# Two heads' value matmuls as 64-column tiles, with their sums by ones columns

### What is the reference?

```python
scores = jnp.einsum('bihd,bjhd->bhij', q, k) / scale     # 16 heads of 64
attn = jax.nn.softmax(scores, axis=-1)
out = jnp.einsum('bhij,bjhd->bihd', attn, v)
out = out.reshape(b, n, N_HEAD * D_V)
return out @ fco_w + fco_b
```

### What was edited?

The two heads of a pair write one bank, the first on partitions 0 to 63, the second on 64 to 127, by two matmuls whose weights are 64 columns wide and stand in different column tiles of TensorE. Two further matmuls with 64 columns of ones as weights put the sums of both heads into a second bank, each sum on all 64 partitions of its head. VectorE then takes one reciprocal of 128x512 and one multiply per pair. The copies, the bf16 split, the broadcast matmuls and the DMAs are gone. The values keep their layout, with the columns of ones unread.

```diff
         def pe_pv(pe, A, s, psb_off):
...
             if kc == 0 and p >= 2:
-                pe.wait_ge(A.nd, 10 * p - 10)
+                pe.wait_ge(A.nd, 2 * p - 2)
             vb = P_VAR + kc * VSTR + 132 * c
-            pe.matmul(obank(p, 0)[0:65, 0:512], POOL[:, vb:vb + 65], pool(psb),
-                      start=(kc == 0), stop=(kc == KC - 1))
-            pe.matmul(obank(p, 1)[0:65, 0:512], POOL[:, vb + 66:vb + 131],
-                      pool(psb + 512), start=(kc == 0),
-                      stop=(kc == KC - 1)).then_inc(A.pv, 1)
-
-        def pe_norm_bcast(pe, A, p, i):
...
-            pe.matmul(obank(p, i // 2)[0:64, 0:512], ones_b[row:row + 1, 0:64],
-                      hilo[:, (i % 2) * 512:(i % 2) * 512 + 512], start=(i % 2 == 0),
-                      stop=(i % 2 == 1)).then_inc(A.fl, 1)
+            o, sm = obank(p, 0), obank(p, 1)
+            first, last = kc == 0, kc == KC - 1
+            pe.matmul(o[0:64, :], POOL[:, vb:vb + 64], pool(psb), start=first,
+                      stop=last, tile_position=(0, 0))
+            pe.matmul(o[64:128, :], POOL[:, vb + 66:vb + 130], pool(psb + 512),
+                      start=first, stop=last, tile_position=(0, 64))
+            pe.matmul(sm[0:64, :], ones_b[:, 0:64], pool(psb), start=first,
+                      stop=last, tile_position=(0, 0))
+            pe.matmul(sm[64:128, :], ones_b[:, 0:64], pool(psb + 512), start=first,
+                      stop=last, tile_position=(0, 64)).then_inc(A.pv, 1)
...
-                    if 9 <= kc <= 12 and p:
-                        pe_norm_bcast(pe, A, p - 1, kc - 9)
...
-        def dve_pairs(dve, A, qq, raw_off, bnc_off):
+        def dve_pairs(dve, A, qq):
             for p in range(8 * qq, 8 * qq + 8):
...
+                oc = (p % 8) * T + (p // 8) * QW
+                rec = PF[:, (p % 2) * 512:(p % 2) * 512 + 512]
                 dve.wait_ge(A.pv, 16 * p + 16)
...
+                dve.reciprocal(rec, obank(p, 1)).then_inc(A.nd, 1)
+                dve.wait_ge(A.nd, 2 * p + 1)
+                dve.tensor_mul(BIG1[:, oc:oc + QW], rec, obank(p, 0)).then_inc(A.nd, 1)
...
         def pe_proj(pe, A, rot_off):
             pe.wait_ge(A.e, NSTEP)
             pe.wait_ge(A.nd, V_NORM)
-            pe.wait_ge(A.ob, 16 * NPAIR * NTS)
```

More of the change, by code:

```diff
@@ L163, in __init__ @@
                 self.nd = sem("norm_dve_" + tag)
-                self.fl = sem("norm_mm_" + tag)
-                self.sd = sem("sums_moved_" + tag)
-                self.ob = sem("o_moved_" + tag)
                 self.pw = [sem("projw%d_%s" % (i, tag)) for i in range(2)]
@@ L190, in build @@
         FF = {1: FfnSems("f1"), 2: FfnSems("f2")}
-        V_NORM = 10 * NPAIR * NTS
+        V_NORM = 2 * NPAIR * NTS
         def ln_psum(i):
@@ L358, in act_qnorm @@
             if g:
-                act.wait_ge(A.nd, 10 * 15)
+                act.wait_ge(A.nd, 2 * 15)
             for k in range(16):
@@ L395, in obank @@
             return (PS_D, PS_E)[h][:, 0:512]
-        def raw_of(p, raw_off):
-            return POOL[0:64, raw_off + (p % 2) * 512:raw_off + (p % 2) * 512 + 512]
         def pe_scores(pe, A, s):
@@ L452, in pe_pairs @@
                 pe_pv(pe, A, 16 * p + 15, psb_off)
-            if qq == 3:
-                for i in range(4):
-                    pe_norm_bcast(pe, A, 31, i)
         def act_pairs(act, A, qq, psb_off):
@@ L479, in dve_pairs @@
             for p in range(8 * qq, 8 * qq + 8):
-                if p:
-                    dve_norm_mul(dve, A, p - 1, raw_off, bnc_off)
-                n = 10 * p
+                oc = (p % 8) * T + (p // 8) * QW
+                rec = PF[:, (p % 2) * 512:(p % 2) * 512 + 512]
                 dve.wait_ge(A.pv, 16 * p + 16)
[L484 to L520, removed]
+                dve.reciprocal(rec, obank(p, 1)).then_inc(A.nd, 1)
@@ L749, in sp_program @@
                              xT[c * 128:(c + 1) * 128, :]).then_inc(s_x[c], 16)
-            sp_pairs(sp, AT["a"], OA_BNC)
-            sp_pairs(sp, AT["b"], OB_BNC)
             sp_store(sp, FF[2])
@@ L845, in pe_program @@
                 if g:
-                    pe.wait_ge(A.nd, 10 * 15 + 8)
+                    pe.wait_ge(A.nd, 2 * 16)
                 pe_qnorm(pe, A, g, OA_SQ)
@@ L980, in dve_program @@
                 dve_qnorm(dve, A, g)
-                dve_pairs(dve, A, 2 * g, OA_XSQ, OA_BNC)
-                dve_pairs(dve, A, 2 * g + 1, OA_XSQ, OA_BNC)
+                dve_pairs(dve, A, 2 * g)
+                dve_pairs(dve, A, 2 * g + 1)
             dve_proj(dve, A, 24)
@@ L1005, in dve_program @@
                 dve_qnorm(dve, A, g)
-                dve_pairs(dve, A, 2 * g, OB_XSQ, OB_BNC)
-                dve_pairs(dve, A, 2 * g + 1, OB_XSQ, OB_BNC)
+                dve_pairs(dve, A, 2 * g)
+                dve_pairs(dve, A, 2 * g + 1)
             dve_proj(dve, A, 32)
```

### Where does the old version spend its time?

The page is one execution under the profiler, slowest core; times in us unless marked ns, Lnnn a source line. Parts: engine busy times, 40 slices in busy tenths (PEclk is TensorE's granted clock), DMA queues, the critical chain, the costliest instruction groups (busy, mean ns, idle before and its releaser), DMA issues.

```text
span 3249.6 us, 33097 instructions; the slowest of 8 cores (3230.6 to 3249.6 us)
## 1 busy us (share of the span) xinstructions
PE 2596.7 (80%) x10664; PEld 910.5 (28%) x10664; DVE 1070.7 (33%) x1554; ACT 1584.7 (49%) x1816; POOL 64.6 (2%) x122
## 2 busy tenths in 40 slices
PE   5567888788873799998848878887888773989989
PEld 1111222122221344343313322222222221434334
DVE  4543444444423021120243334444444431112110
ACT  2248999899910303202212259993999601231310
POOL 0000000000000000000000000000000000000000
PEclk9657999799986999999969989998999896999999
DMA  4000000000016624324001110001000028442531
GB/s 117 0 5 3 5 4 4 3 4 5 4 18 102 114 39 86 59 46 78 1 13 27 22 25 5 4 4 28 4 4 5 8 33 146 87 88 55 108 75 49
DMA packets 36257, 120.96 MB, mean 37 GB/s; under 512 B 7936, under 2 KB 12032, under 8 KB 26880
## 3 DMA queue, kind: packets, MB, share of 16 engines
q0 software_dynamic: 20832, 97.53, 17.7%
q1 hardware_dynamic: 12384, 12.93, 1.4%
q10 hardware_dynamic: 2880, 8.39, 0.7%
HBM read 203.50 MB, written 8.39 MB: 65 GB/s over the span
## 4 chain that ended last, share of the span: by engine, by line
PE 60%; ACT 15%; DVE 9%; DMA 6%; issue 6%; another core or an unknown queue 3%; ACTq 0%; DVEq 0%; SPq 0%; POOLq 0%; POOL 0%
ACT POOL L465 13%; PE PS_A L612 6%; PE PS_A L406 5%; PE PS_B L612 5%; DMA POOL<-w_h 5%; PE PS_C L419 3%; PE PS_A L624 3%; PE PS_E L624 3%; PE PS_B L624 3%; PE PS_D L624 3%; PE PS_D L419 3%; PE PS_C L421 2%; PE PS_E L421 2%; PE PS_A L870 2%
## 5 line engine op out<-in xcount | busy, mean ns | idle before, releaser
L465 ACT ACTIVATE POOL<-PS_A,ebias 128x1024 bf16<-128x1024 f32 x512 | 571.2, 1116 | 73.4 <-PE PS_A L408 24.1
L465 ACT ACTIVATE POOL<-PS_B,ebias 128x1024 bf16<-128x1024 f32 x512 | 571.2, 1116 | 20.7 <-PE PS_C L421 7.9
L612 PE MATMUL PS_A<-BIG,POOL 128*128 128x512 bf16 x1024 | 258.1, 398 | 168.2 <-DMA POOL<-w_h 150.7
L658 ACT ACTIVATE BIG<-PS_A,bcols 128x512 bf16<-128x512 f32 x128 | 88.2, 689 | 544.8 <-PE PS_A L612 544.7
L406 PE MATMUL PS_A<-BIG,POOL 64*128 64x512 bf16 x512 | 195.3, 381 | 102.9 <-ACT POOL L465 98.5
L612 PE MATMUL PS_B<-BIG,POOL 128*128 128x512 bf16 x1024 | 247.1, 385 | 0.0
L406 PE MATMUL PS_B<-BIG,POOL 64*128 64x512 bf16 x512 | 195.2, 381 | 61.7 <-ACT POOL L465 57.4
L495 DVE RECIPROCAL PF<-SCR 33x512 f32<-33x512 f32 x64 | 214.1, 3345 | 72.1 <-DMA SCR<-PF 72.1
L419 PE MATMUL PS_D<-POOL 128*65 128x512 bf16 x512 | 206.9, 404 | 6.1 <-ACT POOL L465 6.1
L419 PE MATMUL PS_C<-POOL 128*65 128x512 bf16 x512 | 211.3, 413 | 0.0
L408 PE MATMUL PS_A<-BIG,POOL 64*128 64x512 bf16 x512 | 200.6, 392 | 0.0
(11 more groups left out here) (169 smaller groups left out, 3181.2 us busy)
## 6 DMA issues: line engine op xcount, KB each, us to landing
POOL<-w_h POOLq DMA_DIRECT2D x64, 1024.0 KB, 8.8
POOL<-w_h POOLq DMA_DIRECT2D x2, 8192.0 KB, 57.6
X<-xT SPq DMA_DIRECT2D x4, 1024.0 KB, 15.7
X<-xT ACTq DMA_DIRECT2D x4, 1024.0 KB, 12.1
BIG<-POOL SPq DMA_DIRECT2D x64, 64.0 KB, 1.9
POOL<-wqkv_kv POOLq DMA_DIRECT2D x16, 256.0 KB, 4.3
POOL<-wqkv_q POOLq DMA_DIRECT2D x16, 256.0 KB, 3.9
yT<-X SPq DMA_DIRECT2D x16, 256.0 KB, 2.4
```

The source lines that it names most:

```text
L465: act.activation(pool(psb_off + (s % 2) * 1024, 1024), AB[s % 2][:, :], AF.Exp, bias=ebias[:, c:c + 1], scale=0.125).then_inc(A.e, 1)
L612: t = pe.matmul(up_bank(uc), pool(w + dc * 512 + j * 128, 128), h_of(ts, dc), start=(dc == 0), stop=(dc == NCH - 1))
L658: act.activation(BIG1[:, uc * 512:uc * 512 + 512], up_bank(uc), AF.Gelu, bias=b_col(48, uc)).then_inc(F.ge, 1)
```

### What were the times without the change?

| | before |
|---|---|
| timed runs, us | 3240.31, 3301.44, 3490.99 (median 3301.44) |
| profiled execution, us | 3250.62 |
| its span on the slowest core, us | 3249.6 |
| spans of the 8 cores, us | 3230.6 to 3249.6 |
| TensorE matmuls busy | 2596.7 us (80%) |
| ScalarE busy | 1584.7 us (49%), of it 1142.4 us in 1024 exponentials |
| VectorE busy | 1070.7 us (33%), of it 214.1 us in 64 reciprocals of 33x512 |
| TensorE idle before the scores, for the exponential | 155.9 us |
| granted TensorE clock, 400 to 560 us | 1.00 |

### Did it help?

The kernel now needs 1.0% less time.

The kernel after took 3203.67 to 3207.60 us in four runs (median 3204.15). Against two runs before (3235.49 and 3240.31 us) the ratio is 0.9898, with a 95% interval of 0.9874 to 0.9922: about 33 us less (25 to 41). Runs in which a die ran at a lower clock, before and in the experiments up to 3670.88 us, are left out of all comparisons.

A forecast was written before the change was run, and what follows sets the result against it. Pace set by two score buffers passed between exponentials and TensorE; about 14 us from broadcasts, 18 from stage ends, perhaps 4 from half-speed projection matmuls and a few mid-second-stage sum to about -38 us: from 3240 to 3250 to 3207 us, range 3150 to 3290.

The forecast's parts named there:

- the loop of two score buffers: Inside both attention stages: 2.30 us for two steps, TensorE's part 1.18 us; any change in its length paid 512 times.
- two column tiles run side by side: Attention steps: value pair and sums pair each take the place of one value matmul; the chain stays near 1.18 us.
- The broadcasts: Attention steps with a broadcast matmul: two steps take 2.41 instead of 2.30 us; four in each of 64 pairs, about 14 us.
- The ends of the stages: After each stage's last pair: waits of 9.12 and 3.66 us shrink to about 4 us; both stages give some 18 us.
- The 4 us hoped for: First projection matmuls after each attention stage, which ran at half speed: perhaps 4 us more gained.
- the relief of VectorE: Attention stages: VectorE gets much less work, but it isn't what the steps wait for; no size given.
- The way to a slower kernel: Attention loop: without column-tile overlap, two more matmuls add about 0.5 us per two steps, 512 times, giving about 3460 us.

### Why was the prediction right?

Forecast were 3207 us, a gain of 38 us from about 3245; measured were 3204 us, a gain of 33 us from 3238. That the time came out nearer than the gain is luck: the runs before that it is compared with were 7 us shorter than the 3245 us of the forecast. The main cause of the gain is the end of each attention stage. Before, the projection stood behind the last pair's normalisation, 15.7 and 16.2 us from the last exponential to its first matmul; with one reciprocal and one multiply it is 6.4 us, 19.1 us less in both stages together. The second cause is that the broadcast matmuls, which spread the reciprocals over 64 partitions, no longer stretch the steps: the four passes of 256 steps are 10.5 us shorter. Another 3 us lie between the two passes of the second attention; no run takes that part apart.

- The forecast held that the loop of two score buffers sets the pace: an exponential of 1.12 us, then 1.18 us of scores and value matmuls on TensorE before the next exponential of the same buffer, once for two steps. This was right. With the second head's matmuls put into the first head's column tile in 14 of 16 steps, so that they follow one another, the loop went from 2.31 to 2.73 us and the kernel to 3411.72 us.
- That two column tiles run side by side, and the value pair and the sums pair each take the place of one matmul, was right: both tiles start within 0.01 us of each other, and the loop is 2.31 us where it was 2.30. The price, up to 0.010 us in each of 512 loops or 5 us (4.1 us as a mean of the eight cores), was not in the forecast.
- The broadcasts were put at 14 us. With only these left out of the kernel before, its passes were 15.6 us shorter on the slowest core and 13.5 us as a mean of the eight. The net gain is 10.5 us, as the 5 us above come off.
- The ends of the stages were put at 18 us and gave 19.1. With the last pair's normalisation left out of the kernel before, so that two copies and a transfer remain, they gave 21.9 us, and the whole kernel took 0.9918 (0.9892 to 0.9945) of the time before, 18 to 35 us less.
- The 4 us hoped for where the first projection matmuls ran at half speed did not come. The wait of 4.51 us that is left is followed by the low clock just as the old waits were; both projections together are 1.1 us shorter. This is the term that failed. With the 5 us above it is more than the distance from 38 to 33, as the ends and, on the slowest core, the broadcasts came out a little larger than forecast.
- That the relief of VectorE is worth nothing was right: with 578 us of extra reciprocals inside the stages the passes took 1188.0 us, against 1188.3 without.
- The way to a slower kernel, tiles that don't overlap, was put at 0.5 us a loop and 3460 us. Measured were 0.42 us a loop, and with them in 14 of 16 steps 3411.72 us.

The low clock, in the windows of the timeline (us; busy us of PE, PEld, DVE, ACT, POOL with instructions; granted clock; share and GB/s of DMA), first the kernel before, from 917 us, where its projection begins:

```profile
917.00:922.00 5.00, 4.81 (x13) 1.77 (x14) 0.00 (x0) 0.00 (x0) 0.00 (x0) 0.53 0.00 0
922.00:927.00 5.00, 4.46 (x21) 1.84 (x19) 0.42 (x1) 0.00 (x0) 0.00 (x0) 1.00 0.00 0
```

and the kernel after, from 902 us:

```profile
902.00:907.00 5.00, 5.00 (x13) 1.72 (x12) 0.00 (x0) 0.00 (x0) 0.00 (x0) 0.53 0.00 0
907.00:912.00 5.00, 4.34 (x21) 1.76 (x18) 0.55 (x1) 0.00 (x0) 0.06 (x1) 1.00 0.00 0
```

The granted clock of 0.53 is a mean over a stretch that is nearly all at the lower of the two levels (1.2 GHz); 13 matmuls fall into its five microseconds and 21 into the next five. Before, TensorE had idled 9.12 and 3.66 us ahead of it, after the change 4.51 us. With the last pair's normalisation left out of the kernel before, it idled 3.10 us, and the five microseconds after that had a granted clock of 0.50.

The loops inside the pairs have a median of 2.299 us in the kernel before without its broadcasts and of 2.306 us in the kernel after. Of these 0.007 us, 0.005 lie between the start of the last value or sum matmul and the next exponential (0.477 and 0.482 us). What makes this hand-over longer stays open.

### What carries over to other kernels?

Look for the loop that hands buffers back and forth, and count only what lies in it or behind its last turn: here 299 us of VectorE work went away and the 33 us came mainly from the stages' ends and from the broadcast matmuls in the loop. If two matmuls use 64 columns each, put them on the two column tiles, and spend the freed slot on work that shortens the tail, as the sums by ones columns do here. The shorter wait did not bring the clock back here, so don't count on it without a row that shows a wait of that length without a drop.

### What was not expected of the hardware?

The matmuls did not start in the program's order between column tiles: with the first head's value and sum matmuls in front of the second head's, the second head's value matmul, third in the program, started 0.01 us after the first matmul and 0.23 us before the second one, and it started before the second one in all 1024 steps of the slowest core. The loop stayed at 2.31 us, which fits: in strict order it would have held one more slot, as two matmuls of one tile start 0.21 to 0.24 us apart. Where the order is changed, in the engine or on the way to it, the traces don't show. The order of tiles in the program was worth about 4 us of 3200 here.
